# The attention core of a retention block with experts: from split fp32r products to plain fp32 ones

## What was changed

The scores, across, state and inside products are made of plain fp32 operands, without high and low parts; the three projections keep theirs.

- In `inside` the values are stationary and the scores move: 16 matmuls of 128 rows, 32 stationary columns (a head's 16 values beside 16 zeros, `v_pad`) and 128 moving columns. Head by head they go round four groups of 32 columns, whose outputs land on PSUM partitions 0 to 31, 32 to 63, 64 to 95 and 96 to 127. The output comes out transposed, so `y_transposes` and the sum L1144 are gone, and the state product is made in transposed form too.
- `scores` has 8 matmuls (4 row groups x 2), `across` and `state_sums` 2 each.
- Score groups 0 to 2 are masked by VectorE out of PSUM; group 3 is copied out by ScalarE (`scores_back`) and masked in place in SBUF by GpSimd.
- TensorE's order in iteration i is now query_projection(i+1), key_transposes(i+1), across(i), x_transposes(i+2), query_transposes(i+1), state_sums(i), inside(i), scores(i+1), key_value_projection(i+2). The old `inside` was one iteration behind its `scores`; now the projection and the small products stand between scores(i) and inside(i). There is one `s_f` for all chunks.
- At the start, VectorE no longer has L1099, tokens_low(1), keys(1), queries(1) and values_low(0) among the routing steps; `scores(0)` waits for rows_done as before, and TensorE projects chunk 1 behind it.
- At the end ScalarE splits both weights of slot 0 ahead of the last output copy, VectorE's w1_low(0) and xs_low(0) come behind the last output_stats, and `layer1(0)` follows `inside(31)` directly. The weights of slot 0 are loaded ahead of the wait for the scatters, those of slot 1 after inside(31). The arenas are laid out anew for that.

```diff
 [TensorE]
             def scores(n, par):
-                pe.wait_ge(s["kqt_h"], n + 1)
-                pe.wait_ge(s["kqt_l"], n + 1)
+                pe.wait_ge(s["k_t"], n + 1)
                 pe.wait_ge(s["q_diag"], QH * (n + 1))
                 for c in range(KC):
-                    for m, (a, b) in enumerate(PASSES):
-                        for g in range(NB):
...
+                    for g in range(NB):
...
+                        last = pe.matmul(ps[:, g, c * QH * P:(c + 1) * QH * P], kq_t[rows, par, 0, c * P:(c + 1) * P],
+                                         q_diag[rows, par, c], start=True, stop=True)
...
             def across(n, par):
+                pe.wait_ge(s["st_f"], n + 1)
+                pe.wait_ge(s["q_t"], n + 1)
+                wait(pe, s["y_t"], n)
                 for c in range(KC):
+                    last = pe.matmul(ps[:, 7, c * P:(c + 1) * P], state_f[:, c], kq_t[:, par, 1, c * P:(c + 1) * P],
+                                     start=(c == 0), stop=False, skip_group_check=True)
             def inside(n, par):
-                pe.wait_ge(s["s_h"], NB * (n + 1))
-                pe.wait_ge(s["s_l_pool"], 2 * (n + 1))
-                pe.wait_ge(s["s_l_dve"], 2 * (n + 1))
+                pe.wait_ge(s["s_f"], (NB - 1) * (n + 1))
+                pe.wait_ge(s["s_masked"], n + 1)
+                pe.wait_ge(s["v"], n + 1)
+                for c in range(KC):
+                    for o in range(QH):
+                        for g in range(NB):
+                            h = c * HP + g * QH + o
+                            last = pe.matmul(ps[g * QR:(g + 1) * QR, 7, c * P:(c + 1) * P], v_pad[:, par, h * 2 * DH:(h + 1) * 2 * DH],
+                                             s_f[:, g, (c * QH + o) * P:(c * QH + o + 1) * P], start=False,
+                                             stop=(c == KC - 1 and o == QH - 1), skip_group_check=True)
+                last.then_inc(s["y_psum"], 1)
 [ScalarE]
+            def scores_back(n):
+                act.wait_ge(s["s_psum"], NB * (n + 1))
+                wait(act, s["y_psum"], n)
+                nc.scalar.activation(s_f[:, NB - 1], ps[:, NB - 1, :], ACT.Copy).then_inc(s["s_raw"], 1)
             def chunk(i, par):
+                output_back(i - 1), queries_back(i), scores_back(i), values(i + 1), keys_back(i + 1),
+                diagonal_queries(i + 1) [two, now out of PSUM], tokens_high(i + 2)
...
+            w_high(0, 0, 0)
+            w_high(1, 0, 0)
+            chunk(NT, NT % 2)
 [GpSimd]
+            def masked_scores(i):
+                pool.wait_ge(s["s_raw"], i + 1)
+                group = s_f[:, NB - 1].rearrange("p (h i) -> p h i", h=HB)
+                nc.gpsimd.tensor_tensor(group, group, C["causal"].unsqueeze(1).to_broadcast([P, HB, P]), ALU.mult).then_inc(s["s_masked"], 1)
             def chunk(i, par):
+                masked_scores(i), chunk_scatter(i + 2)
 [VectorE]
             def chunk(i, par):
+                output_stats(i - 2), state_sum(i - 1), tokens_low(i + 1), new_state(i - 1), masked_scores(i, 0),
+                masked_scores(i, 1), keys(i + 1), masked_scores(i, 2), queries(i + 1)
...
+            chunk(NT, NT % 2)
+            chunk(NT + 1, 1 - NT % 2)
             w1_low(0, 0)
             xs_low(0, 0)
-            chunk(NT, NT % 2)
-            chunk(NT + 1, 1 - NT % 2)
-            chunk(NT + 2, NT % 2)
             w2_low(0, 0)
```

More of the change, by code:

```diff
@@ L536, in chunk @@
[L536 to L571, removed]
@@ L770, in across @@
                 last.then_inc(s["across_done"], 1)
             def inside(n, par):
-                pe.wait_ge(s["s_h"], NB * (n + 1))
-                pe.wait_ge(s["s_l_pool"], 2 * (n + 1))
-                pe.wait_ge(s["s_l_dve"], 2 * (n + 1))
-                for h in range(H):
-                    g, col = h % HP // QH, (h // HP * QH + h % QH) * P
-                    for a in range(2):
-                        last = pe.matmul(ps[:, 7, h // HB * P:(h // HB + 1) * P],
-                                         s_r[:, par, a, g, col:col + P],
-                                         v_wide[:, par, h // HB, h % HB * P:(h % HB + 1) * P], start=False,
-                                         stop=(h == H - 1 and a == 1), skip_group_check=True)
+                pe.wait_ge(s["s_f"], (NB - 1) * (n + 1))
@@ L796, in state_sums @@
                 last.then_inc(s["u_psum"], 1)
-            def y_transposes(n, par):
-                pe.wait_ge(s["y_f"], n + 1)
-                wait(pe, s["y_t"], n)
-                pe.wait_ge(s["st_t"], min(n + 2, NT) if isinstance(n, int) else n + 2)
-                for c in range(KC):
-                    last = pe.transpose(ps[:, 6, c * P:(c + 1) * P], y_f[:, par, c * P:(c + 1) * P], ident)
-                last.then_inc(s["yt_psum"], 1)
             def chunk(i, par):
+                if within(i + 1, NT):
+                    query_projection(i + 1, 1 - par)
@@ L808, in chunk @@
+                if within(i + 1, NT):
+                    key_transposes(i + 1, 1 - par)
                 if within(i, NT):
-                    scores(i, par)
-                if within(i - 1, NT):
-                    state_sums(i - 1, 1 - par)
-                if within(i + 1, NT):
-                    kq_transposes(i + 1, 1 - par)
+                    across(i, par)
                 if within(i + 2, NT):
                     x_transposes(i + 2, par)
-                if within(i - 1, NT):
-                    inside(i - 1, 1 - par)
+                if within(i + 1, NT):
+                    query_transposes(i + 1, 1 - par)
@@ L818, in chunk @@
+                if within(i, NT - 1):
+                    state_sums(i, par)
+                if isinstance(i, int) and i == NT - 1:
+                    pe.wait_ge(s["s_f"], NT * (NB - 1))
+                    slot_transposes(0, 0)
+                if within(i, NT):
+                    inside(i, par)
+                if within(i + 1, NT):
+                    scores(i + 1, 1 - par)
                 if within(i + 2, NT):
                     key_value_projection(i + 2, par)
-                if within(i + 2, NT):
-                    query_projection(i + 2, par)
@@ L822, in chunk @@
-                if within(i - 2, NT):
-                    y_transposes(i - 2, par)
-                if within(i, NT):
-                    across(i, par)
             pe.wait_ge(s["ln_logit"], NG)
@@ L837, in _ @@
             for k in range(2):
-                last = pe.matmul(ps[:, 6 + k, 0:NT * E], token_sets[:, k], mask_bf[:], start=True, stop=True)
+                last = pe.matmul(ps[:, 1 + k, 0:NT * E], token_sets[:, k], mask_bf[:], start=True, stop=True)
             last.then_inc(s["route_psum"], 1)
-            chunk(-1, 1)
+            key_transposes(0, 0)
+            x_transposes(1, 1)
+            query_transposes(0, 0)
             pe.wait_ge(s["rows_done"], 2)
-            pe.wait_ge(s["r_zero"], 2)
+            scores(0, 0)
+            key_value_projection(1, 1)
             run_steps(pe, 0, NT, 4, 28, chunk)
-            def slot_transposes(sl, par):
-                pe.wait_ge(s[f"xs_in{par}"], (sl - par) * 8 + 16)
-                wait(pe, s["xst_h"], sl - 1)
-                wait(pe, s["xst_l"], sl - 1)
-                for k in range(KC):
-                    for j in range(SJ):
-                        last = pe.transpose(ps[:, par, (k * SJ + j) * P:(k * SJ + j + 1) * P], xs[:, par, j, k * P:(k + 1) * P], ident)
-                last.then_inc(s["xst_psum"], 1)
             def layer1(sl, par):
@@ L1151, in chunk @@
                     masked_scores(i, 1)
-                if within(i - 1, NT):
-                    state_sum(i - 1)
+                if within(i + 1, NT):
+                    keys(i + 1, 1 - par)
                 if within(i, NT):
```

318 lines of the change are left out of this document (141 added, 177 removed).

## The program it belongs to

```
q = (xn @ W_q.T).reshape(b, t, h, dh);  k, v likewise      # h = 16 heads of dh = 16
decay = where(diff >= 0, gammas[:, None, None] ** pow_, 0.0)
attn = einsum('bihd,bjhd->bhij', q, k) * decay[None] / scale
y = einsum('bhij,bjhd->bihd', attn, v)
...                                   # group norm of y over time and head features
attention = yn @ W_o.T

probs = softmax(xn @ gate_w.T + gate_b);  top 2 of 8 experts for each token
h = relu(einsum('nd,edh->neh', x_flat, w1) + b1)           # 256 -> 1024
ffn = sum over the two experts of gate * (h @ w2 + b2)     # 1024 -> 256
return x + attention + ffn
```

## The kernel as it stood

| | |
|---|---|
| median of 3 executions | 861.91 us (861.26 to 863.84) |
| the profiled execution | 863.81 us, of which its span is 862.0 us |
| PE, PEld (weight loads) busy | 811.3 us (94%), 775.1 us (90%) |
| VectorE, ScalarE, GpSimd busy | 675.8 us, 605.8 us, 416.1 us |
| mean granted clock of TensorE | 0.98 |
| attention core, first `scores` to first `layer1` | 64.7 to about 352.4 us |
| one chunk, one slot in the steady parts | 8.71 us, 11.95 us |

### One profiled run, no edit

How to read it: one execution, slowest core, us unless ns; L and a number is a source line. 1 busy time by engine, 2 the same in 40 slices (tenths; PEclk the granted TensorE clock), 3 DMA queues, 4 the chain that set the end, 5 groups by cost and what they waited for, 6 DMA issues and landing times.

```text
span 862.0 us, 21824 instructions
## 1 busy us (share of the span) xinstructions
PE 811.3 (94%) x6976; PEld 775.1 (90%) x6976; DVE 675.8 (78%) x1187; ACT 605.8 (70%) x1073; POOL 416.1 (48%) x352
## 2 busy tenths in 40 slices
PE   3947999999999999989999999999999999999967
PEld 1436999999999999989999999999999999999967
DVE  6687888888888889878778787787877878778646
ACT  2825575767666666767887778877788777887690
POOL 2107777777777677043444434444434443344320
PEclk9977999999999999999999999999999999999998
DMA  9984222222222223758888888878888888888239
GB/s 289 364 308 123 75 82 74 80 73 80 68 82 71 78 71 136 272 182 210 213 244 237 249 220 218 229 236 248 232 202 233 238 246 223 212 238 235 47 76 333
DMA packets 89050, 157.89 MB, mean 183 GB/s; under 512 B 26496, under 2 KB 66560, under 8 KB 78976
## 3 DMA queue, kind: packets, MB, share of 16 engines
q1 hardware_dynamic: 74720, 138.87, 49.1%
q0 software_dynamic: 14304, 18.69, 13.5%
HBM read 111.67 MB, written 37.37 MB: 173 GB/s over the span
## 4 chain that ended last, share of the span: by engine, by line
PE 87%; DVE 5%; issue 3%; DMA 2%; ACT 1%; SPq 1%; POOL 0%; POOLq 0%; DVEq 0%; ACTq 0%
PE ps L662 27%; PE ps L869 26%; PE ps L780 12%; PE ps L718 5%; PE ps L752 3%; PE ps L728 2%; PE ps L926 2%; PE ps L854 2%; PE ps L737 2%; PE ps L680 1%; PE ps L767 1%; DMA xn<-x 1%; PE ps L709 1%; PE ps L804 1%; PE ps L672 1%
## 5 line engine op out<-in xcount | busy, mean ns | idle before, releaser
L662 PE MATMUL ps<-arena_r 128*128 128x256 f32 (+1 forms) x2064 | 262.1, 284 | 0.4 <-ACT xn L561 0.4
L662 PEld LDWEIGHTS ps<-arena_r 128*128 128x128 f32 x2064 | 250.6, 191 | 4.8 <-issue 0.6
L869 PE MATMUL ps<-arena_r 128*128 128x256 f32 x1872 | 232.7, 284 | 0.8 <-DVE gn_t L1287 0.8
L869 PEld LDWEIGHTS ps<-arena_r 128*128 128x128 f32 x1872 | 228.9, 193 | 0.9 <-issue 0.9
L452 POOL TENSOR_TENSOR fence_out<-eps_col 128x1 f32<-128x1 f32 x39 | 78.8, 2020 | 260.3 <-DVE arena_f L1217 260.3
L507 ACT ACTIVATE arena_r<-arena_f 128x2048 fp32r<-128x2048 f32 x78 | 145.5, 1921 | 0.0
L454 POOL DMA_INDIRECT sum_rows<-arena_f,pair_slot x78 | 123.8, 1588 | 18.1 <-issue 17.2
L595 ACT ACTIVATE arena_f<-ps,arena_f 128x256 f32<-128x256 f32 x156 | 65.4, 473 | 90.4 <-PE ps L869 77.8
L780 PE MATMUL ps<-arena_r 128*128 128x128 f32 x1024 | 120.5, 276 | 0.0
L780 PEld LDWEIGHTS ps<-arena_r 128*128 128x128 f32 x1024 | 116.9, 192 | 0.0
L1233 DVE TENSOR_TENSOR arena_r<-arena_f,arena_r 128x2048 fp32r<-128x2048 f32 x39 | 89.4, 2292 | 34.8 <-ACT arena_r L507 34.8
(11 more groups left out here) (143 smaller groups left out, 1103.5 us busy)
## 6 DMA issues: line engine op xcount, KB each, us to landing
arena_f<-w SPq DMA_DIRECT2D x78, 1024.0 KB, 6.1
xs_rows<-spare_rows SPq DMA_DIRECT2D x39, 258.0 KB, 3.7
arena_f<-xs_rows SPq DMA_DIRECT2D x39, 258.0 KB, 3.9
pair_chunk<-xn SPq DMA_DIRECT2D x32, 256.0 KB, 2.5
arena_f<-b SPq DMA_DIRECT2D x39, 128.0 KB, 4.0
xn<-x SPq DMA_DIRECT2D x8, 512.0 KB, 8.9
x_chunk<-xn SPq DMA_DIRECT2D x32, 128.0 KB, 2.0
arena_f<-sum_rows SPq DMA_DIRECT2D x8, 512.0 KB, 7.5
```

The lines of the kernel that those rows point to most:

```text
L662: last = pe.matmul(out_ap, lhs(a), rhs(b), start=start and n == 0, stop=stop and n == 2, **kw)
L869: last = pe.matmul(ps[:, 2 + hp, o * SLOT:(o + 1) * SLOT], w1_r[par][:, a, at:at + P], xs_r[:, b, k * SLOT:(k + 1) * SLOT], start=(m == 0 ...
```

## Measured

New time over old: 0.9036, so faster.

The changed kernel takes **779.65 us** (median of 4 runs, 778.48 to 781.34) against 862.88 in the runs beside them: a ratio of 0.9036 (0.9008 to 0.9064), 9.6% faster. Forecast were 834.0 with a range from 780 to 858. The direction was right, the size a third of the real one, and the result lies just outside the range. It is the first rival, priced at 783.

What follows compares the result with a forecast made beforehand. TensorE's issue bounds the stage: its parts sum to 7.9 us a chunk instead of 8.7, and with front, end and a 1.75 us clock charge the gain is 27.9, from 861.9 to 834.0 us; range 780 to 858.

Steps and rivals of the forecast that it cites:

- the first rival: In scores and inside, pairs overlap too: scores 0.95, inside 1.2, a period of 6.25, 783 us; chance 0.22.
- The price of a plain fp32 record: TensorE's small products: 0.84 ns a column, 0.107 us for 128 columns, 0.215 for 256, two records a product.
- The front: Start of the core: GpSimd's scatters delay its mask, so inside(0) starts at 73.4 and inside(1) at 81.3.
- T + 8.5: End of the core: `layer1(0)` starts 8.5 us after T, the end of scores(31) at 314.2, so at 322.7.
- the half clock of `layer1(0)`: End of the core: after TensorE idles some 4 us, the layer runs slower, charged once at 1.75 us.
- The step that failed: In scores, only the next product's first record runs beside a product's second, one record a product: 1.94 us.
- the same argument of pairs: In inside, a product again costs one record: 16 x 0.107 + 0.107 = 1.82, taken as 1.85 us.
- Both lower bounds: Four tiles abreast: scores 0.95 us with the fill, inside 1.2 us at 0.038 a record.
- The two new changes of shape: TensorE leaving the full array for tiles, into inside and from it to scores: 0.2 us a chunk.
- The rival with both abreast: All four tiles filled in scores and inside: 0.95 and 1.2 us, a period of 6.25, 783 us; chance 0.22.
- the pairs: The forecast itself: second records wait, scores 1.94 and inside 1.85, 7.9 us a chunk, 834.0 us; chance 0.42.
- the last rival: Column groups don't overlap and pairs serialise scores: inside 3.5, scores 1.94, a period of 9.5, 885 us; chance 0.14.

Runs made afterwards that it cites:

- e3: Changed kernel with the eight products of scores ordered by row group, four records in a row to one tile: 780.7 us.
- e5: Changed kernel with inside taking two products of a column group in a row, four records to one tile: 780.6 us.
- e1: Changed kernel with inside taking all four products of one column group in a row, then the next group: 821.8 us.
- e6: Changed kernel with inside taking three products of each group in a row (six records), then the fourth product of each: 802.7 us.
- e2: Changed kernel with all outputs of inside sent to PSUM partitions 0 to 31, one column group: 863.1 us.
- e4: Changed kernel with inside on the full array in plain fp32, scores stationary and a head's 16 values moving: 905.5 us.
- e12: e11 with VectorE making w1_low(0) and xs_low(0) ahead of the last output statistics: 772.33 us.
- e10: Changed kernel, slot 0's w1 and row splits before the last output copy and statistics, its hidden values before slot 1's weights: 776.4 us.
- e8: Changed kernel with all four masks on VectorE, without ScalarE's copy and GpSimd's mask, output statistics moved a step forward: 775.75 us.
- e11: Changed kernel with the edits of e8 and e10 together: 775.05 us.

## Review

### Why the prediction was wrong, point by point

**Right.** What bounds the stage: TensorE, before and after. The price of a plain fp32 record: 0.107 us for 128 columns is seen as 0.109, and 0.215 for 256 as 0.216; across and the state sums 0.45 each for 0.48. VectorE, ScalarE and GpSimd hidden in the steady part, where no wait of TensorE on them is left. The front: GpSimd late at the first insides, inside(0) at 73.75 for 73.4. The end: T + 8.1 for T + 8.5, and the half clock of `layer1(0)`. (The 7.51 us of the earlier trace rows from which that was priced are slot 2's `layer1`, behind the stop for the group norm, not work of slot 1; the size held.)

**The step that failed** is in scores and inside: "the second waits for the first; if starts keep their order, only the next product's first record runs beside the second", from which came 1.94 and "the same argument of pairs", 1.85. Both lower bounds stood beside them, 0.95 and 1.2, worked out from the row groups of the earlier trace rows; measured are 1.07 and 1.01. The second record does wait for the first, but it does so at its own tile, and the records behind it go on to theirs (the in-flight windows, e3, e5). The false part was to take the order of issue for an order of starts over all tiles. e1 and e6 show where that order does bite: from the fifth record in a row on. For inside even my lower bound was too high. It took 0.038 a record from the whole 0.91 us of the old scores, in which the second four records start 0.22 us after the first four and the later ones every 0.12. In the new inside that first distance is 0.13 and the others 0.109, 0.027 a record: eight rounds of four are 0.87 of the 1.01 us, and 0.14 are the first fill and the change of shape.

The other terms hardly matter. The two new changes of shape are within the 2.08. Scores, inside and changes are 1.9 less than forecast, the transposes and small products 0.15 less, and the first kv record behind the row groups costs 0.16 more. Sum 1.9 us a chunk; 29 of those are the 55 us between 834 and 779.65.

**Chances.** The rival with both abreast had 0.22, the pairs 0.42, on an argument without a row. The row that spoke to it, 24 records in 0.91 us, had no two records in a row for one tile, so it could not decide; a range down to the bound's own value less its uncertainty (783 with a chunk 0.2 us less, 777) would have held the result. Against the last rival, and the rule of the Trainium skill, "TensorE: Matmul & The Clock Gate", Part 3, that a weight load overlaps matmuls in flight only when the row group differs: the windows above show loads and matmuls of four column groups, which share all rows, under way together, and e2 against the changed kernel, 3.61 and 1.01 us, shows what the groups are worth, 3.6 times. The measurement decides against that rule for 32-column groups.

What stays open: that a tile has room for exactly three waiting records is inferred from the starts of e1 and e6 and from the two variants with four in a row; whether what waits is counted in matmuls or in matmuls with their loads wasn't tried. Why the clock fell in e4 without a stop wasn't tried, nor why it fell in e12, behind stops of 1.9 and 1.5 us, and not in e10, behind stops of 1.3 and 2.0. And split fp32r products with the values stationary in column groups weren't run, so that no run shows what plain fp32 itself added to the gain.

### What to carry to other kernels

Price small products by tile, not by engine: four neighbouring groups of rows or columns run beside each other even with plain fp32, whose two records a product make its own tile slow but not the others, as long as no tile gets more than four records in a row. Put the operand with few columns into the stationary place if that makes groups of 32; the same 16 products took 1.01 us so, 3.6 with all outputs in one group and 3.5 with the wide operand stationary. And when a stage shrinks by a third, look at its two ends: here a mask behind a queue of scatters and the order of two weight splits were worth 7 us of 780.

### What the runs showed of the hardware that I had not expected

- Order of issue doesn't bind the tiles up to four records in a row to one tile: inside takes 1.01 us with one product of a group in turn, 1.05 with two, 1.74 with three and then one, 2.39 with four.
- TensorE's granted clock can fall while its records show no idle time: 0.84 in e4 from 120 to 240 us, whose inside has 32 loads of 128 columns with 16 moving columns each, against 1.00 in e1 and e2 in the same stretch, with weight loads for 104 and 106 of the 120 us (105 in e4).
- The length of the stop ahead of `layer1(0)` doesn't tell what it costs. Behind stops of 4.4, 3.9 and 3.9 us (changed kernel, e8, e11) the layer took 7.48, 8.31 and 7.49 us, behind 2.0 us (e10) 5.98, and behind 1.5 us (e12) 8.18.
